# Causal mask by a VectorE add in PSUM, and a third buffer of probabilities with the exponents moved ahead of the copies

### Which function is being tuned?

```python
q = (x @ Wq + bq).reshape(b, h, t, dh)
k = (x @ Wk + bk).reshape(b, t, h, dh).transpose(0, 2, 3, 1)
v = (x @ Wv + bv).reshape(b, t, h, dh).transpose(0, 2, 1, 3)
logits = jnp.einsum('bhtd,bhds->bhts', q, k) * scale
mask = jnp.triu(jnp.full((t, t), -jnp.inf, dtype=x.dtype), k=1)
weights = jax.nn.softmax(logits + mask, axis=-1)
out = jnp.einsum('bhts,bhsd->bhtd', weights, v)
out = out.transpose(0, 2, 1, 3).reshape(b, t, h * dh)
return out @ Wo + bo
```

### Which lines change?

The score products end without the fourth, bf16 matmul (identity x mask); VectorE adds the fp32 mask to the diagonal 128x128 block in PSUM and waits for its own add before it takes the maximum. A third buffer of probabilities is used by n % 3; its place in SBUF differs for the first head, the last head and those between. The exponent of n waits for the transposes of n - 3, no longer for those of n - 2. On ScalarE the exponent of n + 2 is moved ahead of the copies of n. VectorE's and TensorE's order of work over the steps stays. The first of the two gate/up weight loads of the last layer now waits, as the second did, for value product 60 of 64.

```diff
-        ident_b = keep.tile("ident_b", [P, P], BF16)
-        causal = SbufPlan(nc, top - 4 * P, top).tile("causal", [P, P])
-        causal_b = keep.tile("causal_b", [P, P], BF16)
+        causal = keep.tile("causal", [P, P])
...
+        third_first = cursor(third_at[0]).tile("third_first", [P, TOK])
+        third_last = cursor(third_at[1]).tile("third_last", [P, TOK])
+        third = cursor(ap_.at).tile("third", [P, TOK])
+
+        def probs_at(n):
+            if n % 3 < 2:
+                return probs[n % 3]
+            return third_first if n < TOK // P else third_last if n >= (NH - 1) * TOK // P else third
...
         def load_ffn_weights(e, f):
             for i in range(2):
-                if f == 1 and i == 1:
+                if f == 1 and i == 0:
                     e.wait_ge(pv_made, NH * NT // 2 - 4)
                 e.dma_start(f32(wgu[i][:]), wgu_dram[i]).then_inc(ld["wgu"], 16)
...
             def scores(n):
...
-                    diagonal = piece == count - 1
                     mm = product(e, acc[:, 0:w], [
                         (cut(q[h % 2], slice(None), slice(i * P, (i + 1) * P)),
-                         cut(kT[h % 2], slice(None), slice(b, b + w)))], last=not diagonal)
-                    if diagonal:
-                        mm = e.matmul(acc[:, w - P:w], ident_b[:], causal_b[:], start=False, stop=True)
+                         cut(kT[h % 2], slice(None), slice(b, b + w)))])
...
             def exp(n):
                 h, i = divmod(n, NT)
                 e.wait_ge(max_done, n + 1)
-                if n >= 2:
-                    e.wait_ge(turned, turned_before(n - 1))
+                if n >= 3:
+                    e.wait_ge(turned, turned_before(n - 2))
...
             for n in range(NH * NT):
...
-                turned_hi(n)
                 if n + 2 < NH * NT:
                     exp(n + 2)
+                turned_hi(n)
...
             def row_max(n):
...
                 _, src = score_views(n)
+                step, count = score_pieces(i)
+                at = (i + 1) * P - (count - 1) * step
+                diagonal = psum[:, 2 * (n % 2) + count - 1, at - P:at]
+                nc.vector.tensor_tensor(diagonal, diagonal, causal[:], ALU.add).then_inc(masked, 1)
+                e.wait_ge(masked, n + 1)
                 nc.vector.tensor_reduce(neg_max[:, h, i:i + 1], src, ...
```

More of the change, by code:

```diff
@@ L237, in hybrid_block @@
         qstage0 = cursor(first, ap_.at).tile("qstage0", [P, HH, NH, HTOK])
+        third_at = [0, ap_.at]
         kT = [ap_.pair(f"kT{i}", [P, TOK]) for i in range(2)]
-        v2 = [ap_.pair(f"v2{i}", [P, NT, 2 * DH]) for i in range(2)]
+        v2 = [ap_.pair("v20", [P, NT, 2 * DH])]
+        third_at[0] = ap_.at
+        v2.append(ap_.pair("v21", [P, NT, 2 * DH]))
         probs = [ap_.tile(f"probs{i}", [P, TOK]) for i in range(2)]
+        third_first = cursor(third_at[0]).tile("third_first", [P, TOK])
[5 more added lines that the diff above has]
+            return third_first if n < TOK // P else third_last if n >= (NH - 1) * TOK // P else third
         qstage = [qstage0, cursor(late).tile("qstage1", [P, HH, NH, HTOK])]
@@ L270, in hybrid_block @@
         group_made = sem("group_made")
-        consts_cast = sem("consts_cast")
+        masked = sem("masked")
         out_stored = sem("out_stored")
@@ L453, in score_views @@
             if step == BANK:
-                return probs[n % 2][:, 0:width], both.rearrange("p a b -> p (a b)")[:, 0:width]
-            return (probs[n % 2][:, 0:width].rearrange("p (a b) -> p a b", b=step), both[:, :, 0:step])
+                return probs_at(n)[:, 0:width], both.rearrange("p a b -> p (a b)")[:, 0:width]
+            return (probs_at(n)[:, 0:width].rearrange("p (a b) -> p a b", b=step), both[:, :, 0:step])
         def turned_before(n):
@@ L796, in pe_mamba @@
             x_dbl_rows(1)
-            e.wait_ge(consts_cast, 2)
             e.wait_ge(relu_done, CT)
@@ L1030, in turn @@
                         mm = e.transpose(psum[:, 4 + t % 2, (j - a) * P:(j - a + 1) * P],
-                                         probs[n % 2][:, j * P:(j + 1) * P], ident[:])
+                                         probs_at(n)[:, j * P:(j + 1) * P], ident[:])
                     mm.then_inc(turned, 1)
@@ L1849, in _ @@
             e.wait_ge(consts_made, 3)
-            nc.vector.tensor_copy(ident_b[:], ident[:]).then_inc(consts_cast, 1)
-            nc.vector.tensor_copy(causal_b[:], causal[:]).then_inc(consts_cast, 1)
             for g in range(NT // 2):
@@ L1927, in norm @@
                 e.wait_ge(inv_done, n + 1)
-                pr = probs[n % 2][:, 0:(i + 1) * P]
+                pr = probs_at(n)[:, 0:(i + 1) * P]
                 nc.gpsimd.tensor_scalar(pr, pr, row_inv[:, h, i:i + 1], 0.0, ALU.mult, ALU.add).then_inc(normed, 1)
```

### Where does the old version spend its time?

The page is one execution under the profiler, slowest core; times in us unless marked ns, Lnnn a source line. Parts: engine busy times, 40 slices in busy tenths (PEclk is TensorE's granted clock), DMA queues, the critical chain, the costliest instruction groups (busy, mean ns, idle before and its releaser), DMA issues.

```text
span 869.5 us, 16300 instructions
## 1 busy us (share of the span) xinstructions
PE 810.2 (93%) x6032; PEld 705.7 (81%) x6032; DVE 643.1 (74%) x1115; ACT 522.9 (60%) x993; POOL 462.0 (53%) x516
## 2 busy tenths in 40 slices
PE   5989789879889899998999999999999999999998
PEld 4666677769767778877989999899999999998877
DVE  6989999999897666557666676666776666767754
ACT  6878999999873221135656556556565555656322
POOL 3521899989991703616555465554655545554100
PEclk9999899999999899999999999999999999999999
DMA  7663611211101301761011110111110111203000
GB/s 249 215 205 120 246 42 57 63 42 49 49 26 36 109 1 37 263 246 37 13 37 50 37 43 11 35 50 37 50 28 11 49 38 49 76 4 132 1 25 25
DMA packets 29742, 62.93 MB, mean 72 GB/s; under 512 B 2688, under 2 KB 15776, under 8 KB 29152
## 3 DMA queue, kind: packets, MB, share of 16 engines
q1 hardware_dynamic: 29664, 61.89, 21.4%
HBM read 48.05 MB, written 13.83 MB: 71 GB/s over the span
## 4 chain that ended last, share of the span: by engine, by line
PE 63%; POOL 8%; DVE 5%; ACT 5%; issue 5%; POOLq 0%; ACTq 0%; DVEq 0%
PE psum L316 19%; PE psum L317 18%; PE psum L318 18%; POOL weighted L2038 8%; PE psum L1030 7%; ACT decay L1244 2%; DVE neg_max L1790 1%; PE psum L1017 1%; DVE oT_lo L1810 1%; ACT oT_hi L1392 1%; DVE states L1636 1%; ACT scaledT L1263 1%; ACT probs L1375 1%; DVE f_tanh L1695 0%; DVE hid_lo L1749 0%
## 5 line engine op out<-in xcount | busy, mean ns | idle before, releaser
L1929 POOL TENSOR_SCALAR probs<-probs,row_inv 128x128 f32<-128x128 f32 (+7 forms) x128 | 96.9, 757 | 182.2 <-DVE row_inv L1796 182.1
L2038 POOL TENSOR_TENSOR weighted<-states,rows 128x512 f32<-128x512 f32 x128 | 155.2, 1251 | 7.7 <-DVE states L1636 5.8
L1386 ACT ACTIVATE pT_hi<-psum 128x512 fp32r<-128x512 f32 (+2 forms) x186 | 84.2, 487 | 101.1 <-PE psum L1030 101.1
L1375 ACT ACTIVATE probs<-psum,neg_max 128x128 f32<-128x128 f32 (+7 forms) x128 | 95.2, 743 | 24.0 <-DVE neg_max L1790 19.8
L1804 DVE TENSOR_TENSOR pT_lo<-psum,pT_hi 128x512 fp32r<-128x512 f32 (+2 forms) x186 | 96.9, 549 | 10.5 <-ACT pT_hi L1386 9.3
L1790 DVE TENSOR_REDUCE neg_max<-psum 128x1 f32<-128x128 f32 (+7 forms) x128 | 95.5, 747 | 7.8 <-PE psum L1017 7.3
L743 PE MATMUL psum<-ident,scaledT 128*128 128x128 f32 x496 | 80.7, 287 | 19.9 <-DVE states L1636 13.1
L1244 ACT ACTIVATE decay<-dt,aneg 128x512 f32<-128x512 f32 x124 | 88.7, 715 | 7.1 <-DVE states L1636 6.9
L1030 PE MATMUL psum<-ident,probs 128*128 128x128 f32 x576 | 85.4, 275 | 5.2 <-DVE pT_lo L1804 4.1
L318 PE MATMUL psum<-pT_hi,v_lo 128*128 128x256 f32 (+1 forms) x308 | 86.7, 282 | 0.0
L317 PE MATMUL psum<-pT_lo,v_hi 128*128 128x256 f32 (+1 forms) x308 | 86.6, 281 | 0.0
(11 more groups left out here) (209 smaller groups left out, 2251.0 us busy)
## 6 DMA issues: line engine op xcount, KB each, us to landing
rows<-bc_dram SPq DMA_DIRECT2D x33, 256.0 KB, 3.2
xn<-q_dram SPq DMA_DIRECT2D x16, 512.0 KB, 4.0
idx<-in_indices SPq DMA_DIRECT2D x8, 696.0 KB, 5.5
wq_raw<-in_Wq SPq DMA_DIRECT2D x8, 512.0 KB, 3.9
q_dram<-qstage SPq DMA_DIRECT2D x1, 4096.0 KB, 13.5
q_dram<-qstage SPq DMA_DIRECT2D x1, 3072.0 KB, 13.6
wgu_hi<-wgu_dram SPq DMA_DIRECT2D x2, 1392.0 KB, 7.7
wgu_lo<-wgu_dram SPq DMA_DIRECT2D x2, 1392.0 KB, 8.1
```

Source lines behind the costliest of these rows:

```text
L1375: nc.scalar.activation(dst, src, ACT.Exp, bias=neg_max[:, h, i:i + 1], accum_out=row_sum[:, h, i:i + 1]).then_inc(exp_done, 1)
L2038: nc.gpsimd.tensor_tensor(weighted[c], state(j), rows[s % 3][:], ALU.mult).then_inc(weighed, 1)
```

### How fast was the old version?

| | |
|---|---|
| time, median of 3 runs | 870.82 us (870.11 to 873.42) |
| profiled execution, time | 871.31 us |
| profiled execution, span | 869.5 us |
| TensorE matmul (PE) busy | 810.2 us, 93% |
| TensorE weight load (PEld) busy | 705.7 us, 81% |
| VectorE (DVE) busy | 643.1 us, 74% |
| ScalarE (ACT) busy | 522.9 us, 60% |
| GpSimd (POOL) busy | 462.0 us, 53% |
| TensorE on the chain of work that ended last | 63% |

### What was predicted before the run?

The prediction took a VectorE and ScalarE ring without overlap as the bound, with TensorE waiting: 4.1 us plus 0.2 of waits per step, 1.0 us more over 128 steps, 120 us, giving 990 us, range 945 to 1035.

### Faster or slower?

Run time went up by 12.6%.

The change makes the kernel slower: 980.53 us median (979.31 to 984.91) against 871.92 us, a ratio of 1.126 with a 95% interval of 1.124 to 1.129. The forecast was 990 us, between 945 and 1035.

What follows compares the result with a forecast made beforehand.

Steps and rivals of the forecast that it cites:

- the ring: VectorE and ScalarE: maximum, exponent, copy, lo part, next maximum run without overlap each step, 4.1 us; third buffer does not help.
- TensorE was the limit before: Attention loop of the kernel before: TensorE is the limit, busy 119.72 of 120 us; a step takes 3.33 us.
- The size of a turn: Per step: VectorE work 2.27 + 0.28, its idle time 0.75 and 0.49, and an estimated 0.3, together 4.1 us.
- the 0.3: Per step: an estimated 0.3 us for hand-overs, the accumulator read and the wait for the mask add.
- 0.2 us more for waits of K, V and output copies: Per step: these waits raise 4.1 to 4.3 us, 1.0 us more than before, 120 us over 128 steps.
- The add, 0.28 us and its wait: VectorE: one 128x128 mask add per step, about 0.28 us, plus the wait for its result.
- The removed matmuls: TensorE: 128 mask matmuls fall away, 0.07 us each, worth at most about 9 us.
- The time on the other side: If VectorE and ScalarE overlap more than read, TensorE stays the limit and the time is 862 us; faster had chance 0.05.
- The weight loads of the last layer: Final weight loads: they start later but should land within the last head; no size given.

### Why was the prediction right, and where it was not?

The main cause of the slowdown from 871.9 to 980.5 us is ScalarE's new order against VectorE's old one. With the exponent of step n + 2 ahead of the copies of step n's transposes, most steps run through maximum, exponent, copy, lo part and the next maximum with no two of them side by side. That order alone, put into the kernel before, took 933.8 us; the whole change with the copies put back ahead of the exponents took 877.6 us. A step takes 4.1 us, where TensorE's work needs about 3.3. The 46.7 us between the order alone and the whole change are an estimated 28 us for the add, which lengthens the ring (1.84 us a head of eight steps, 15 heads), and for the most part TensorE's clock, 0.96 in the loop after the change and 1.00 before it and with the order alone.

**TensorE was the limit before.** Right. Issuing every transpose twice made the kernel before 55 us slower (926.46 us) and left the time of the changed kernel where it was (978.95 us). The second figure flatters: with the doubled transposes the clock of the loop was 1.00 in place of 0.96, and at the same clock they cost about 1.1 us a head, where they cost 3.8 before. The limit moved away from TensorE in most steps, not in all.

**A ring of VectorE and ScalarE, which the third buffer does not open, and for which TensorE waits.** Right for five steps of a head's eight: they keep their length to within 0.01 us when every transpose is issued twice. The order alone, with two buffers and the mask matmul, ran the same ring, and the whole change has it with three. After the change VectorE waited 140.4 us of 440 for the copies of the transposes and ScalarE 208.6 us for the maxima. But the prediction put the ring into every step. In three steps of eight the way from a lo part to the next maximum leads through TensorE's transposes and products, which make up 23% of the chain of waits in the loop. The Trainium skill, page "Perfetto Trace Analysis", section "Tensor Engine Instruction (MATMUL, LD_WEIGHTS)", says that ScalarE, VectorE and GpSimd take their instructions strictly first in, first out. The trace agrees: the matmuls of the 128-key scores had all started by 477.27 us, yet VectorE stood idle until the lo part ahead of them in its list at 478.70, and took up their add only at 480.31.

**The size of a turn: VectorE's 2.27 us, the add's 0.28, idle time of 0.75 in the exponent and 0.49 in the first copy, and 0.3 for hand-overs, the read and the add's wait.** Nearly right: 4.1 us was the sum. Between 440 and 880 us there are 107 inverse row sums, so a step took 4.11 us. VectorE is busy for 269.0 us of the 440, which is 2.51 us a step, and idle for 1.60: 1.31 before the lo part (140.4 over 107), 0.22 before the output's lo part, 0.03 before K's. Without these last two waits, which the prediction counts apart, a step takes about 3.9 us. The term that was too large is the 0.3: the exponent and the first copy, 1.24 us by their means, already account for most of the 1.31.

**0.2 us more for waits of K, V and output copies, so 4.3 us, 1.0 us more a step and 120 us in all.** The sum is inexact: 4.3 less 3.33 is 0.97 us, which is 124 us over 128 steps. The waits are there, about 0.25 us, nearly all of them for the output copies. Of VectorE's old waits before K's and V's lo parts, 29.4 and 20.6 us, 3.7 and 0.4 are left, as ScalarE now makes those copies while VectorE is late. The step grew by 0.83 us (33.1 less 26.5 us, over eight), less than forecast, as the 0.3 for hand-overs was too much. Even this 0.83 holds about 0.14 us that the prediction did not have, the lower clock: a head at clock 1.00 takes 32.0 us, and the 15 heads take 33.1 on average. Without that loss, an estimated 17 us over 15 heads, the time would have been near 963 us. So the forecast of 990 came within 10 us by some luck.

**The add, 0.28 us and its wait.** Right in size where the ring runs: at clock 1.00 six turns of a head are 0.25 to 0.34 us longer with the whole change than with the order alone, and the turns from 128 and 384 keys are as long (3.23 and 3.21, 4.40 and 4.40 us). The mask matmul, the two buffers and the old weight loads are the other differences.

**The removed matmuls are worth at most about 9 us, and 862 us if TensorE stays the limit.** The time on the other side was wrong. The mask add alone, with the copies ahead of the exponents as before, took 876.15 us, 4.8 us more than before. The price of the add was left out of that case: VectorE comes later with its lo parts, and TensorE waits for it 8.4 us of 340. By the starts of the 1024-key maximum, two heads take 53.9 us where they took 53.3. What the removed matmuls gave by themselves was not measured apart from the add, so that the bound of 9 us stands untested.

**The weight loads of the last layer start later and land within the last head.** Right as far as seen. They are issued from 887.8 to 890.5 us and take at most 11.2 us to land, and the last maximum of the last head starts at 904.2. With the copies ahead of the exponents, third buffer and later loads make no difference that the intervals can tell (877.56 us with them, 876.15 without).

The Trainium skill, page "Perfetto Trace Analysis", section "Engine Utilization", says: "In a well-optimized kernel, at least one of the engines should approach full utilization." That is what parts the two profiles. Before, TensorE was busy for 119.72 us of the 120 between 560 and 680 us; after, the busiest engine there is TensorE with 100.52, and VectorE has 73.35. Here, where none is near full, the limit is an order and its waits.

### What carries over to other kernels?

Before an instruction is moved ahead on one engine, write down for both engines which of the other's results each next instruction needs, and follow the arrows round once. If they come back to the same place one step later, the step takes at least the sum of the links, however many buffers there are; compare that sum with the step of the limiting engine. And an engine with a third of its time idle is not free for more work: the add alone, on an engine busy for 68% of the loop, cost more than the matmul it replaced. When two times are compared, look at the granted clock as well: the doubled transposes looked free in a run whose clock was 1.00 where it had been 0.96.

### What did the runs show of the hardware?

TensorE's clock did not go the same way in every head. In each head of the changed kernel from the second on, TensorE waits 2.0 us for a lo part and then makes transposes and value products. In the head from 475.72 us the wait ends at 479.54, and soon after it the granted clock is 0.50, the 1.2 GHz level in place of 2.4:

```profile
481.00:484.00 3.00, 3.00 (x16) 3.00 (x16) 1.23 (x3) 1.41 (x5) 2.23 (x3) 0.50 0.02 7
```

There products of 256 columns start 0.21 us apart. In the head from 509.14 us the same wait of 2.00 us ends at 512.96, the clock stays at 1.00, and they start 0.12 us apart. The four timed runs of the changed kernel had a mean clock of 0.960 to 0.967, with every transpose twice 0.986 to 0.991.

With VectorE's lo part moved one step later, TensorE was busy for 416.95 of 560 us of the loop, and the granted clock there was 0.82. After a wait of 3.01 us, products of 256 columns started 0.21 us apart here too.

Of the doubled transposes, 576 more 128x128 matmuls in fp32, each cost 95 ns where TensorE was the limit (54.9 us over 576). That is more than the 0.083 us expected, which is what three transposes take up to the start of the next product in the kernel before (605.61 to 605.86 us). Two transposes of that group start about 0.11 us apart.
